# Weight refills issued by GpSimd, its block copies on VectorE, and another order of loads at the second seam

**Profile.** The page is one execution under the profiler, slowest core; times in us unless marked ns, Lnnn a source line. Parts: engine busy times, 40 slices in busy tenths (PEclk is TensorE's granted clock), DMA queues, the critical chain, the costliest instruction groups (busy, mean ns, idle before and its releaser), DMA issues.

```text
span 1414.4 us, 56945 instructions
## 1 busy us (share of the span) xinstructions
PE 1261.6 (89%) x25666; PEld 840.6 (59%) x25666; DVE 1106.6 (78%) x2148; ACT 591.2 (42%) x845; POOL 113.5 (8%) x121
## 2 busy tenths in 40 slices
PE   5799889889977766648999999999999999999997
PEld 1344444444457766637666666666666666666665
DVE  6899999999967644522788888888878878888897
ACT  1334442443355644423444444444444434444432
POOL 0000000000013322213001001001010010000000
PEclk9999999999999999987999999999999999999999
DMA  9999999999979999996599999999999999999997
GB/s 324 349 349 349 345 348 347 347 348 346 347 228 334 365 360 362 365 278 195 209 405 379 396 367 374 376 342 401 371 359 385 364 345 362 361 361 363 363 403 297
DMA packets 350700, 490.56 MB, mean 347 GB/s; under 512 B 11642, under 2 KB 217498, under 8 KB 350490
## 3 DMA queue, kind: packets, MB, share of 16 engines
q1 hardware_dynamic: 339290, 471.41, 97.0%
q0 software_dynamic: 2208, 7.35, 2.3%
q10 hardware_dynamic: 8992, 8.65, 1.8%
HBM read 344.76 MB, written 142.61 MB: 345 GB/s over the span
## 4 chain that ended last, share of the span: by engine, by line
PE 56%; DMA 6%; SPq 5%; issue 2%; DVE 0%; POOL 0%; ACT 0%; DVEq 0%
PE psum L813 18%; PE psum L825 17%; PE psum L836 10%; PE psum L800 10%; SPq L264 5%; DMA ring<-w 5%; PE psum L786 2%; DMA ring<-x 1%; DVE ring L659 0%; DVE work L653 0%; POOL work L350 0%; SPq L276 0%; DVEq L107 0%; ACT spectrum L487 0%; SPq L278 0%
## 5 line engine op out<-in xcount | busy, mean ns | idle before, releaser
L659 DVE TENSOR_TENSOR ring<-psum,ring 128x512 f32<-128x512 f32 x512 | 328.1, 686 | 151.1 <-PE psum L836 145.9
L480 ACT ACTIVATE work<-psum 128x1024 f32<-128x1024 f32 x256 | 248.6, 1022 | 390.1 <-PE psum L825 389.8
L526 DVE BATCH_NORM_STATS2 cells<-ring 128x6 f32<-128x256 f32 x1024 | 338.8, 416 | 23.0 <-DMA ring<-x 22.9
L653 DVE STREAM_TRANSPOSE work<-ring 128x2048 f32<-128x2048 f32 x128 | 301.1, 2352 | 31.4 <-DMA ring<-x 31.4
L710 PE MATMUL psum<-ring,const 64*64 64x512 f32 x2048 | 240.7, 607 | 34.0 <-DMA ring<-x 20.7
L813 PE MATMUL psum<-work,w_cur 32*64 32x512 f32 x4096 | 261.1, 603 | 8.2 <-DVE work L653 6.0
L825 PE MATMUL psum<-const,spectrum 64*128 64x256 f32 x2048 | 253.5, 387 | 1.2 <-ACT spectrum L487 0.8
L836 PEld LDWEIGHTS psum<-const,work 64*128 64x128 f32 x4096 | 157.1, 139 | 105.1 <-issue 92.3
L825 PEld LDWEIGHTS psum<-const,spectrum 64*128 64x128 f32 x2048 | 188.5, 190 | 34.5 <-issue 14.8
L786 PE MATMUL psum<-ring,work 128*64 128x64 f32 x4096 | 134.2, 223 | 63.9 <-DMA ring<-w 39.8
L836 PE MATMUL psum<-const,work 64*128 64x64 f32 x4096 | 172.6, 225 | 2.2 <-DVE ring L659 2.2
(11 more groups left out here) (65 smaller groups left out, 529.6 us busy)
## 6 DMA issues: line engine op xcount, KB each, us to landing
ring<-x SPq DMA_DIRECT2D x256, 512.0 KB, 8.7
ring<-x SPq DMA_DIRECT2D x128, 1024.0 KB, 10.5
out<-ring SPq DMA_DIRECT2D x127, 1024.0 KB, 7.8
ring<-w SPq DMA_DIRECT2D x128, 512.0 KB, 8.9
mixed_modes<-work ACTq DMA_DIRECT2D x32, 256.0 KB
work<-mixed_modes POOLq DMA_DIRECT2D x14, 512.0 KB, 10.2
out<-ring SPq DMA_DIRECT2D x4, 256.0 KB, 3.2
work<-mixed_modes SPq DMA_DIRECT2D x2, 384.0 KB, 10.8
```

The costliest lines, as they stand in the source:

```text
L480: nc.scalar.activation(tail_cell[u % 2][:, :, i:i + 3:2, :].rearrange("p m r q -> p r m q"), psum[:, 2 * i:2 * i + 2, :].rearrange("p r (m ...
L526: ins = nc.vector.bn_stats(cells[:, n % 2, two, g:g + 2, :].rearrange("p e k -> p (e k)"), rows[:, :, 2 * g:2 * g + 4].rearrange("p h (e c ...
L653: nc.vector.transpose(xt[u % 2], x_flat[u % USLOTS]).then_inc(xt_ready, 1)
L659: ins = nc.vector.tensor_tensor(row, psum[:, bank, :], row, ALU.add)
```

**Old kernel.**

| | us |
|---|---|
| median of three runs (lowest, highest) | 1413.66 (1413.36, 1416.1) |
| the profiled execution's own time | 1416.2 |
| its span in the profile | 1414.4 |
| PE busy with matmuls | 1261.6 (89%) |
| VectorE busy | 1106.6 (78%) |
| ScalarE busy | 591.2 (42%) |
| GpSimd busy | 113.5 (8%) |

**Computes.**

```python
def ref(x, w0, w1, res_w, res_b):                     # x here is _gn(x): 32 groups
    res = jnp.einsum('nhwi,io->nhwo', x, res_w) + res_b
    x_ft = jnp.fft.rfft2(jnp.transpose(x, (0, 3, 1, 2)), s=(r, r), norm='ortho')
    blk0, blk1 = x_ft[:, :, :m, :m], x_ft[:, :, r - m:, :m]        # m = 32
    out0 = jnp.einsum('nixy,xyio->noxy', blk0, W0)    # W0, W1 complex, (32, 32, 64, 64)
    out1 = jnp.einsum('nixy,xyio->noxy', blk1, W1)
    ...                                               # out_ft: zeros but for out0, out1
    y = jnp.transpose(jnp.fft.irfft2(out_ft, s=(r, r), norm='ortho'), (0, 2, 3, 1))
    return jax.nn.silu(y + res)
return x + ref(_gn(x), ...)
```

**Change tried.** The 56 refills of weights are issued by GpSimd, on its own queue and with semaphores of their own; the sync engine still loads the first eight blocks' weights. VectorE makes the block copy of partitions 96 to 127 behind its own. The sync engine's load of the early modes is thereby no longer behind the refills. Of the third stage's first loads, unit 1 waits for the late modes, units 2 to 5 for 4, 8, 12 and 16 inverse pieces, units 6 and 7 for 16 (before: unit 2 for the late modes, units 4 to 7 for 8, 12, 16 and 20). The first eight blocks of PE's loop are written out, since they wait on other semaphores.

```diff
--- before.py
+++ after.py
@@ -189,10 +189,10 @@
         chan_ready = sem("chan_ready")
         blocks_cleared = sem("blocks_cleared")
         w_loaded = [sem(f"w_loaded{s}") for s in range(XSLOTS)]
+        w_refilled = [sem(f"w_refilled{s}") for s in range(XSLOTS)]
         z_ready = sem("z_ready")
         dve_blocks = sem("dve_blocks")
         act_blocks = sem("act_blocks")
-        pool_blocks = sem("pool_blocks")
         mix_done = sem("mix_done")
         mix_banks = sem("mix_banks")
         mixed_stored = [sem(f"mixed_stored{m}") for m in range(4)]
@@ -273,32 +273,28 @@
                     sp.wait_ge(fh_done, 4 * N)
                 load_weights(s, 0)
                 load_weights(s + 1, 0)
-            with sp.Fori(0, 7) as it:
-                for s in range(XSLOTS):
-                    sp.wait_ge(mix_done, 4 + 8 * it + s + 1)
-                    load_weights(s, it + 1)
-
-
-            def load_unit(s, unit):
-
-                sp.dma_start(x_unit[s], x_units[:, ds(BAND * unit, BAND), :]).then_inc(x2_loaded[s], 16)
-
-            def store_unit(s, unit):
-
-                sp.wait_ge(added, unit + 1)
-                sp.dma_start(out_units[:, ds(BAND * unit, BAND), :], x_unit[s]).then_inc(stored[s], 16)
-
             for m in range(4):
                 sp.wait_ge(mixed_stored[m], 16 * 7)
             for ri in range(2):
                 sp.dma_start(first_modes[ri * KH:ri * KH + KH - 16].rearrange("p (g t) o -> p g (t o)", t=4),
                              mixed_out[0, ri, 0:KH - 16]).then_inc(early_loaded, 16)
+
+
+            def load_unit(s, unit):
+
+                sp.dma_start(x_unit[s], x_units[:, ds(BAND * unit, BAND), :]).then_inc(x2_loaded[s], 16)
+
+            def store_unit(s, unit):
+
+                sp.wait_ge(added, unit + 1)
+                sp.dma_start(out_units[:, ds(BAND * unit, BAND), :], x_unit[s]).then_inc(stored[s], 16)
+
             for s in range(USLOTS):
                 sp.wait_ge(mix_done, 4 + KH - 8 + s + 1)
-                if s == 2:
+                if s == 1:
                     sp.wait_ge(late_loaded, 32)
-                elif s >= 4:
-                    sp.wait_ge(ih_done, 4 * (s - 2))
+                elif s >= 2:
+                    sp.wait_ge(ih_done, min(4 * (s - 1), ROUNDS))
                 load_unit(s, s)
             store_unit(0, 0)
             store_unit(1, 1)
@@ -343,11 +339,17 @@
                 pool.dma_start(scale_quad[32 * r:32 * (r + 1), :, :], scale_dram.rearrange("(a c) n -> c a n", a=2)
                                ).then_inc(scales_loaded, 16)
 
-            pool.wait_ge(blocks_cleared, 3)
-            for i in range(KH):
-                pool.wait_ge(z_ready, i + 1)
-                pool.wait_ge(mix_done, i + 1)
-                nc.gpsimd.tensor_copy(blocks[96:128, i % 4, :, :, 3], zed[96:128, i % 2]).then_inc(pool_blocks, 1)
+            def load_weights(s, it):
+                rows = w0_rows if s < 4 else w1_rows
+                for part in range(2):
+                    pool.dma_start(ring[:, s, part * CELL // 2:(part + 1) * CELL // 2].rearrange(
+                                       "p (a q f) -> p a q f", a=1, f=4 * C),
+                                   rows[:, 4 * it + s % 4:4 * it + s % 4 + 1, part * GK // 2:(part + 1) * GK // 2, :]
+                                   ).then_inc(w_refilled[s], 16)
+
+            for i in range(XSLOTS, KH):
+                pool.wait_ge(mix_done, 4 + i - XSLOTS + 1)
+                load_weights(i % XSLOTS, i // XSLOTS)
 
             pool.wait_ge(scales_loaded, 16 * BAND)
             pool.wait_ge(res_loaded, 96)
@@ -376,7 +378,6 @@
                     nc.gpsimd.tensor_scalar(w_cur[:, n % 2, a, :], w_quad[:, a, :], scale_quad[:, a, n:n + 1], None,
                                             ALU.mult).then_inc(weights_ready, 1)
 
-            pool.wait_ge(pool_blocks, KH)
             scale_weights(0)
             pool.wait_ge(weights_ready, 2)
             pool.wait_ge(correction_ready, 1)
@@ -632,16 +633,15 @@
                     find_correction()
                 if i >= 2:
                     dve.wait_ge(act_blocks, i - 1)
-                    dve.wait_ge(pool_blocks, i - 1)
                     dve.wait_ge(dve_blocks, i - 1)
                 k, sign = (4 * it + s, 1) if s < 4 else (MODE - 4 * it - (s - 4), -1)
                 combine(k, sign, zed[:, i % 2]).then_inc(z_ready, 1)
                 dve.wait_ge(z_ready, i + 1)
                 dve.wait_ge(mix_done, i + 1)
-                nc.vector.tensor_scalar(blocks[0:32, i % 4, :, :, 0], zed[0:32, i % 2], 1.0, None, ALU.mult
+                nc.vector.tensor_scalar(blocks[0:32, i % 4, :, :, 0], zed[0:32, i % 2], 1.0, None, ALU.mult)
+                nc.vector.tensor_scalar(blocks[96:128, i % 4, :, :, 3], zed[96:128, i % 2], 1.0, None, ALU.mult
                                         ).then_inc(dve_blocks, 1)
             dve.wait_ge(act_blocks, KH)
-            dve.wait_ge(pool_blocks, KH)
             dve.wait_ge(dve_blocks, KH)
 
 
@@ -770,12 +770,28 @@
                 ins.then_inc(shifts_summed, 1)
 
 
-            with pe.Fori(0, 8) as it:
+            for s in range(8):
+                pe.wait_ge(dve_blocks, s + 1)
+                pe.wait_ge(act_blocks, s + 1)
+                pe.wait_ge(w_loaded[s], 32)
+                if s % 2 == 0:
+                    pe.wait_ge(mix_banks, s // 2 + 1)
+                for t in range(4):
+                    for e in range(2):
+                        for v in range(2):
+                            for g in range(2):
+                                q = 2 * t + g
+                                ins = nc.tensor.matmul(
+                                    psum[C * g:C * (g + 1), s // 2, (4 * (s % 2) + t) * C:(4 * (s % 2) + t + 1) * C],
+                                    blocks[:, s % 4, 2 * q + e, v, :, :, :].rearrange("p f n r -> p (f n r)"),
+                                    w_slot[s][:, q, e, :, v],
+                                    start=(e, v) == (0, 0), stop=(e, v) == (1, 1))
+                ins.then_inc(mix_done, 1)
+            with pe.Fori(1, 8) as it:
                 for s in range(8):
                     pe.wait_ge(dve_blocks, 8 * it + s + 1)
                     pe.wait_ge(act_blocks, 8 * it + s + 1)
-                    pe.wait_ge(pool_blocks, 8 * it + s + 1)
-                    pe.wait_ge(w_loaded[s], 32 * (it + 1))
+                    pe.wait_ge(w_refilled[s], 32 * it)
                     if s % 2 == 0:
                         pe.wait_ge(mix_banks, 4 * it + s // 2 + 1)
                     for t in range(4):
```

More of the change, by code:

```diff
@@ L275, in _ @@
                 load_weights(s + 1, 0)
-            with sp.Fori(0, 7) as it:
-                for s in range(XSLOTS):
-                    sp.wait_ge(mix_done, 4 + 8 * it + s + 1)
-                    load_weights(s, it + 1)
+            for m in range(4):
+                sp.wait_ge(mixed_stored[m], 16 * 7)
+            for ri in range(2):
+                sp.dma_start(first_modes[ri * KH:ri * KH + KH - 16].rearrange("p (g t) o -> p g (t o)", t=4),
+                             mixed_out[0, ri, 0:KH - 16]).then_inc(early_loaded, 16)
             def load_unit(s, unit):
```

**Predicted.** The prediction took transfers to bound the mixing stage (change 0, within 4 us) and PE what follows the seam. It took 4 us gained at the seam: 1413.7 - 4 = 1409.7 us, between 1400 and 1418.

**Effect.** The kernel now needs 0.72% less time.

| | before | changed |
|---|---|---|
| median, us (lowest, highest; runs) | 1413.66 (1409.35, 1416.97; 7) | 1403.44 (1399.96, 1407.98; 7) |
| ratio of the changed kernel to before, 95% interval | | 0.9928, 0.9909 to 0.9947 |
| span in the profile, us | 1414.4 | 1406.1 |
| its own time, us | 1416.2 | 1407.98 |

A forecast was written before the change was run, and what follows sets the result against it.

The forecast's parts named there:

- one megabyte less ahead of the late modes: At the seam: unit 1 no longer stands before the late modes, worth about 2.7 us.
- the early modes as much again: At the seam: early modes (0.79 MB) go out ahead of the last weights, about 2.7 us, some given back by sharing.
- The chain at the seam: Last mixed store issued at 625.11 us, late load released at 631.40, PE waiting until 638.03; 4 us gain taken here.
- The mixing stage at 0, within 4 us: Mode-mixing stage: bound by transfers at 361 GB/s, 3.33 us a block, so no gain or loss beyond 4 us.
- GpSimd and VectorE are no bound: Mixing: two transfers cost GpSimd about 1.5 us of a 3.33 us block; VectorE is busy 12.6 us of 20.
- The strongest way to slower: Mixing: software queue feeds weights at 300 GB/s, a block takes 3.93 us, 56 add 34 us, 1448 us; slower 0.24.
- The 202 GB/s: Software queue at 634 us: not its own limit, as the sync queue's load of the same tensor fell to about 200.

**Why the prediction was right in its direction and short in its size.**

The measured time, 1403.44 us, is 10.2 us under the time before, where the prediction had 4 us and a range of 1400 to 1418.

**The main cause.** The larger part of the gain comes from one wait: the third stage's unit 1, one megabyte, goes out only when the late modes are there. The changed kernel with that wait alone dropped took 1411.9 us, 8.4 us more (0.49% by the ratios, 0.9977 against 0.9928), and with the whole old order of the unit loads 1411.3 us. With that wait kept and the other units at their old waits it took 1406.2 us. The rest can be read in two ways. The kernel before and the changed one with the old order are 0.21% apart, and that is the new queue, the early modes and the block copy moved from GpSimd to VectorE together. The changed kernel with its refills back on the sync engine (1407.8 us) is 0.33% from the changed kernel, which is the queue and the early modes without the copy; the new order and the moved copy are then 0.39%, and most of those 0.39% show behind the seam, as its inverse pieces start only 1.06 us earlier than before. The wait is worth more once the refills have left the sync queue, for the reason given next, so the parts cannot simply be added.

**The step that was mis-sized.** The prediction said that one megabyte less ahead of the late modes is about 2.7 us, and the early modes as much again, of which sharing gives some back; it took 4 us in all. The new order, together with the moved copy, was worth 0.39% (5.5 us) with the refills on the sync engine; with them on GpSimd the order alone was worth 0.51% (7.2 us), and unit 1 alone 0.49% (6.9 us). One thing was left out. With the refills on another queue the sync engine is free early, while the weights are still under way: the last refill was issued at 596.5 us and landed 23.8 us later (before, the last was issued at 609.9 us, and a refill landed in a median of 9 us). The sync engine issued unit 0 at 598 to 600 us instead of 614, and with the old order unit 1 at 603.4 us, so a free unit 1 runs beside the last weights, not behind them. In the kernel with the old order 1.10 MB moved on the sync queue between 612 and 626 us, in the changed kernel none, and the last mixed store was issued at 628.69 instead of 623.15 us. Of those 5.5 us some 1.8 were there already when unit 0 was issued, which the edit cannot have caused, and the megabyte at 380 GB/s is, as an estimate, about 2.7; the last 1.0 is not accounted for. It may be PE's clock. Behind the waits for weights it was granted at 0.50, 0.83 and 0.85 of full speed in the three stretches of 5 us from 610 us, where the changed kernel had 1.00, and a block took 3.45 us instead of 2.10. But the changed kernel had such a block as well, just before (3.47 us at 606.66 us, with the clock at 0.66), so the clock's share in the difference is open. The Trainium skill, in "DMA: Bandwidth & Descriptors", section "Queues, rings and completion order", says that each DMA engine takes turns between the queues that have work for it, a packet at a time. By that rule a load on a second queue takes its share from the first; the trace agrees, with 22.3% of the engines for the sync queue while the software queue had 49.8%.

**The chain at the seam.** The prediction read it from the last mixed store, which released the late load 6.3 us after its issue, to the start of the inverse pieces. That chain was the right one: it ends 6.2 us earlier in the changed kernel (631.86 us for 638.03). The shorter way from the store to the late load is 4.1 of it (2.2 us instead of 6.3), the earlier issue of the store 2.0. With unit 1 held and the refills on the sync engine the late load followed the store by 2.8 us, so there the reason was as predicted. By the medians the gain is 10.2 us and by the spans 8.3; what exceeds the 6.2 us at the seam lies behind it and is not located.

**The mixing stage at 0, within 4 us.** So the prediction put it, and that is right in the sum and incomplete in its parts. The rate did move, from 360 to 379 GB/s, while the last store was issued 2.0 us earlier and the 0.79 MB of early modes had to pass inside the stage. Some 7 of those GB/s came without the software queue: with the refills back on the sync engine and the copy still on VectorE mixing moved at 367. The first 53 us of mixing, from 427 us, hardly gained: the rate was 354 GB/s for 351, and PE ran 1081 matmuls for 1330 before, which it had made good by 500 us (1746 for 1721). It paused seven times for 2.1 to 3.0 us for nothing that the profile shows, in the blocks written out and in the loop's first pass; before, two pauses were as long. What the rate is worth in time stays open. The changed kernel with its refills back on the sync engine was 1.1 us slower by the medians, and 4.1 us later at the first inverse piece, than the changed kernel with the early modes held until block 55 was mixed; but the two also differ in when the early modes went out (612.45 and 591.32 us) and unit 0 (615.03 and 594.40 us). The place of the early modes stays open as well: holding them from 574.99 to 591.32 us cost 3.2 us by the medians and 1.05 us at the first inverse piece, and the place that they had before, 611.56 us, was never tried with the refills on GpSimd.

**GpSimd and VectorE are no bound.** Right: a transfer took 748 ns to issue where 732 was used, and VectorE was busy 13.1 us of 20 where 12.6 was forecast. In all of mixing its copy ended 5.4 us of PE's waits, the weights 37.3.

**The strongest way to slower did not happen.** It was a software queue that feeds the weights at 300 GB/s only. The 202 GB/s that the trace before had at 634 us, while that queue read the later modes, was, as argued, not the queue's limit: with weights it brought the transfers to 379 GB/s.

**What to carry to other kernels.**

Where a chain ends on a small transfer or on the last blocks of a stage, look at which loads for the next stage run beside them, and hold back each that is not needed until the chain is through: one megabyte held was worth 7 to 8 us here, with the refills on another queue. Whether holding unit 0 as well would pay was not tried. Moving a stream of transfers to another queue also frees the queue that it leaves, and what stood behind it there now comes early; its waits have to be set anew. A forecast of such a change should price the stretch in which the freed loads now run, not only the one in which they ran.

**What the runs showed of the hardware.**

- The software queue, which GpSimd issues to, moved the same weights in packets of 3.6 KB in the mean at 379 GB/s. The hardware queues of the sync engine and of ScalarE moved them in 1.0 KB packets at 367 GB/s, with the copy on VectorE in all three. Whether the packet size or the queue makes the difference was not tried apart. The Trainium skill, in "DMA: Bandwidth & Descriptors", section "Rules for kernel authors", says that spreading transfers over the issuing engines does not help bandwidth, as they run on the same DMA engines. Between the two hardware queues the trace agrees; between them and the software queue it differs by 3%, and the measurement decides.
- In the inverse pieces PE often stood still once more, for nothing that the profile shows, shortly before it went over to the images, and then ran slower: its clock was granted at 0.60 and 0.51 of full speed in the two groups shown, 1.00 in those of the second trace. The changed kernel's timeline:

```profile
653.29 3.24 PE L816 MATMUL psum<-const,work 128*32 128x128 f32 x59 [3.82 <-issue]
...
657.30 3.78 PE L841 MATMUL psum<-const,spectrum 64*128 64x256 f32 x16 [0.77 <-ACT spectrum L488]
```

  and that of the kernel with the early modes held, where the gap is missing:

```profile
646.42 6.19 PE L817 MATMUL psum<-const,work 128*32 128x128 f32 x187 [1.03 <-issue]
653.41 2.00 PE L842 MATMUL psum<-const,spectrum 64*128 64x256 f32 x16 [0.80 <-ACT spectrum L489]
```

  The gap was 3.15 us before, 3.82 in the changed kernel, 4.69 with the old order, 3.1 with unit 1 alone held and with the refills on ScalarE, 1.7 with the refills on the sync engine, and missing with unit 1 free and with the early modes held. The three profiled executions with the short gap or none were 4.1 to 6.7 us faster than the medians of their kernels, those with the two longest gaps 3.4 and 4.5 us slower. So a single profile can differ by several us for a reason that no edit here explains, and medians, and moments ahead of the gap, are the better things to compare. What PE waits for in it wasn't tried.
